# All dense tiles of layer 2 in one stage: a graph network kernel on one core

## The chip, the core and the metric

The kernel is one program on one core of a Trainium2 chip. The core has TensorE (PE, matrix products into PSUM), VectorE (DVE), ScalarE (ACT), GpSimd (POOL) and SyncE (SP), each with its own instruction stream. They meet only at semaphores. Data moves between the memory outside (HBM) and the memory on the core by DMAs that an engine issues; gathers and scatters by a list of row numbers are indirect DMAs, issued by GpSimd. The metric is the time of the kernel on the device in microseconds (us). Before the change its median of three runs is 3575.0 us (3573.22 to 3579.89).

## The reference

A graph of 100000 nodes with 64 features and 25000 edges sorted by target. First comes a network of three layers (64 to 128, 128 to 128, 128 to 64), each of this form, the first two followed by a batch normalization, a relu and, for the second, a residual:

```python
agg = segment_sum(x[src], dst) / clip(deg, 1)
h = agg @ Wl.T + x @ Wr.T + b
```

Then x1 = layernorm(x + h). Then a relational layer: each edge takes x1[src] through the matrix of its edge type (32 types), the results are averaged per target, x1 @ self_weight + bias is added, and the output is layernorm(x1 + that).

With four nodes to an edge, most nodes get no message. The kernel computes every node as if it had none ("dense tiles") and writes these rows to the output; nodes that are the target of an edge are computed again with their messages, and a last stage scatters them over the dense rows.

## The kernel before, in words

A dense tile is 512 nodes, four per partition; there are 196 of them, and the last has 160 nodes. An edge group is 512 edges, in four columns of 128; there are 49 (`E_GROUPS`). The program is a row of stages, each with its own buffers and semaphores and with a barrier between it and the next: ordering, layout, lookup, sums of layer 0, layer 0 and 1 with the statistics of the batch normalizations, then

- the stage "layer2", here the **layer-2 edge stage** (from L1891; tiles named `layer_...` in the profile): for each edge group it computes the layer-2 inputs of the source and the target rows, the messages, their sums per target (`agg2`) and the rows `u_src`, `u_dst`;
- the stage "dense", here the **gather stage** (from L2158; tiles `dense_...`): for each edge group GpSimd gathers rows of `agg2` (L2205), VectorE adds them to `ue` and normalizes (`rows`, L2258), and GpSimd scatters x1 in the order of the relation types (L2213);
- relations (from L2302) and the final stage.

**A dense tile** (`class DenseRows`, L1665) goes through four steps on TensorE. `first` (L1735, L1736) multiplies the loaded xT. ScalarE's `relu0` (L1783) follows. `second` (L1743) is one product of 512 columns, and `relu1` (L1789) and VectorE's `residual` (L1844) follow. `third` (L1753, L1757) writes the sums into one of two PSUM banks `pU`. Then two norms: ScalarE's four squares with their sums (L1795) and a root (L1803), VectorE's reciprocal and four scalings (L1850, L1853), the four squares of the result and a root on ScalarE again, and VectorE's reciprocal and product (L1860, L1864). ScalarE issues the load of a later tile's xT (L1704), SyncE stores the result (L1721). The order is written out by hand: at position d TensorE does `second(d+1)`, `first(d+2)`, `third(d)`; ScalarE does the squares of d-1, relu1 of d+1, the root of d-1, the second squares of d-2, relu0 of d+2 and the second root of d-2; VectorE does the first norm of d-1, the residual of d+1 and the second norm of d-3.

Before the change two dense tiles go with each edge group in both stages (`PER` = 2, L1663): tiles 0 to 97 in the layer-2 edge stage, tiles 98 to 195 in the gather stage.

**An edge group in the layer-2 edge stage** on TensorE: four transposes of the gathered rows (`turn_rows`, L1995), 10 products of 64 columns, seen as 20 instructions (`runs.add`, L277), two products of 512 columns into `pH1` (`second`, L2005 and L2006), four products on the carried row (`runs.carry`, L284), and the products that give messages and u of the source rows (`third`, L2021) and of the target rows (`third_t`, L2012). ScalarE copies the transposed rows (L2064) and applies two relus (L2060, L2068). VectorE compares the target numbers (`runs.select`, L262, L264), adds the residuals (L2105, L2109), keeps and scales the sums (L291, L297), and writes messages and u (L2123, L2124, L2127; L2114, L2117).

SyncE's stream per group g is, in this order: load the index list of group g+3 (L1927), load the target numbers of g+2 (L250), store agg2 (L1948), store u_src and u_dst of g+1 (L1936, L1938, which wait for VectorE), load the five tiles of g+3 (L1923 to L1932), store two dense results (L1721). GpSimd waits for the index list and gathers (L1984). Most tiles have two buffers.

In this stage `pH1` is shared: `second` of the edge rows and `second` of the dense tiles write the same PSUM bank, so they wait for each other's relu. `GroupSums` has one PSUM bank there for its sums.

**In the gather stage** GpSimd's order is gather(g+2), scatter(g). VectorE's before the change is

```python
rows(g, slot, turn, 0); rows(g, slot, turn, 1); rows(g, slot, turn, 2)
dense.vector(eng, PER * g, PER * slot, turn)
dense.vector(eng, PER * g + 1, PER * slot + 1, turn)
rows(g, slot, turn, 3)
```

Part 0 waits for the gather (L2262) and does the add and the statistics, part 3 waits for ScalarE's root (L2246) and writes x1.

## Time and profile before

| | before |
|---|---|
| median of the runs | 3575.0 us |
| span of the profiled execution | 3565.1 us |
| TensorE busy (matmuls) | 2970.5 us, 83% |
| VectorE busy | 2094.5 us, 59% |
| ScalarE busy | 1301.3 us, 37% |
| GpSimd busy | 1939.5 us, 54% |
| first load of the gather stage | 2308.33 us |
| first load of the relations stage | 2875.53 us |

The span is that of one execution, taken by the profiler. Its times are counted from the span's start. A line of a timeline gives the start, the time to the end of the last of the merged instructions, the engine, the source line, what is written and read, and in brackets how long the engine had been idle and what released it. "ACTq", "SPq" and "POOLq" are instructions of the sequencer, such as the issue of a DMA. Matmuls are pipelined: the time from one row's start to the next row's start is what a group of matmuls costs, and its own duration reaches some 0.2 us into the next. An fp32 product shows as two instructions. The clock is the share of 2.4 GHz that TensorE was granted.

### The profile page before, as it was taken

How to read it: one execution, taken by the hardware profiler on the slowest of the kernel's cores; microseconds unless marked ns; L12 is line 12 of the kernel's file. 1: busy time of each engine (PE TensorE's matmuls, PEld its weight loads, DVE VectorE, ACT ScalarE, POOL GpSimd, SP SyncE). 2: the span in 40 equal slices, each digit the busy share in tenths (PEclk: the TensorE clock that was granted, in tenths of full speed). 3: DMA queues.
4: the chain of work that ended last, by engine and by line, in shares of the span. 5: the costliest groups of instructions: out<-in, count | busy, mean ns of one | idle time of the engine just before them, and what ended most of it. 6: DMA issues, size and time to landing. Idle time of an engine off the chain costs nothing. (4 is left out here: it accounts for less than half of the span.)

```text
span 3565.1 us, 66382 instructions
## 1 busy us (share of the span) xinstructions
PE 2970.5 (83%) x15867; PEld 2287.0 (64%) x15867; DVE 2094.5 (59%) x7291; ACT 1301.3 (37%) x5067; POOL 1939.5 (54%) x2086
## 2 busy tenths in 40 slices
PE   4997799599999989969999999887777756677675
PEld 2665789466666654437888888765555534666665
DVE  4672344377777743336666666565656621777776
ACT  0000000044444444435666666576666621000000
POOL 2787676666666610002222232277777766677777
PEclk9998677799999999989999999999999955555555
DMA  4544455488888856655666666544444434222222
GB/s 149 157 114 123 121 133 132 108 192 194 192 188 195 193 152 196 191 167 152 176 171 180 180 170 176 146 81 77 82 80 81 73 103 121 74 70 74 74 71 58
DMA packets 557067, 478.19 MB, mean 134 GB/s; under 512 B 251816, under 2 KB 452865, under 8 KB 556057
## 3 DMA queue, kind: packets, MB, share of 16 engines
q1 hardware_dynamic: 463367, 373.89, 34.3%
q0 software_dynamic: 60096, 73.27, 16.0%
q10 hardware_dynamic: 33552, 30.46, 3.0%
q8 instruction: 17, 0.28, 0.0%
q14 instruction: 35, 0.29, 0.0%
HBM read 308.48 MB, written 170.09 MB: 134 GB/s over the span
## 5 line engine op out<-in xcount | busy, mean ns | idle before, releaser
L1984 POOL DMA_INDIRECT layer_A<-agg,layer_idx x196 | 194.8, 994 | 798.2 <-DMA layer_idx<-slot_home 751.5
L277 PE MATMUL final_run_sums<-final_M,final_run_R 128*128 128x64 f32 x980 | 220.5, 422 | 144.6 <-DMA final_M<-msg_by_rel,final_idx 140.3
L277 PEld LDWEIGHTS final_run_sums<-final_M,final_run_R 128*128 128x128 f32 x980 | 212.8, 331 | 157.4 <-issue 154.6
L790 POOL DMA_INDIRECT lookup_xg<-in_x,lookup_idx x196 | 233.3, 1191 | 60.1 <-issue 53.1
L1270 POOL DMA_INDIRECT layer_Z<-agg,layer_idx x196 | 187.1, 955 | 126.8 <-DVE slot_idx L1446 75.1
L2205 POOL DMA_INDIRECT dense_A<-agg,dense_idx x196 | 197.2, 1006 | 91.4 <-issue 49.4
L1041 POOL DMA_INDIRECT agg_Z<-in_x,agg_idx x196 | 192.3, 981 | 86.1 <-issue 45.9
L1753 PE MATMUL dense_pU<-U_x,dense_xT 128*128 128x256 f32 x392 | 134.7, 429 | 122.9 <-DVE dense_dh L1844 122.9
L2465 POOL DMA_INDIRECT final_M<-msg_by_rel,final_idx x196 | 199.1, 1016 | 69.8 <-issue 45.7
L2474 POOL DMA_INDIRECT out<-final_o,final_idx x196 | 198.0, 1010 | 71.4 <-issue 59.1
L1260 POOL DMA_INDIRECT layer_tab<-dst_flat,layer_tile_idx x196 | 190.4, 971 | 84.5 <-issue 44.8
L2213 POOL DMA_INDIRECT x_by_rel<-dense_x,dense_idx x196 | 193.6, 988 | 61.2 <-issue 59.1
L1302 PE MATMUL layer_pH<-layer_h0d,Wr1T 128*128 128x512 f32 x392 | 199.7, 591 | 0.5 <-DVE statD L1414 0.4
L1414 DVE BATCH_NORM_STATS2 statD<-layer_pH 128x512 f32 (+1 forms) x196 | 135.5, 691 | 97.9 <-PE layer_pH L1302 97.9
L219 ACT ACTIVATE layer_agg_out<-layer_run_kept,weight_col 128x128 f32<-128x128 f32 x196 | 78.7, 402 | 297.7 <-DVE layer_run_kept L214 295.4
L277 PE MATMUL agg_run_sums<-agg_xs,agg_run_R 128*128 128x65 f32 x980 | 149.0, 320 | 14.6 <-DVE agg_run_Q L264 9.7
L1753 PEld LDWEIGHTS dense_pU<-U_x,dense_xT 128*128 128x128 f32 x392 | 68.3, 205 | 143.3 <-DVE dense_dh L1844 140.5
L277 PEld LDWEIGHTS agg_run_sums<-agg_xs,agg_run_R 128*128 128x128 f32 x980 | 146.3, 238 | 17.8 <-DVE agg_run_Q L264 10.1
L1364 ACT ACTIVATE layer_h0d<-layer_pH,bn 128x512 f32<-128x512 f32 x196 | 149.7, 764 | 17.9 <-PE layer_pH L1296 17.7
L836 PEld LDWEIGHTS lookup_pGram<-lookup_xd 128*64 128x64 f32 x1568 | 106.8, 138 | 65.7 <-issue 65.0
L1757 PEld LDWEIGHTS dense_pU<-U_h,dense_dh 128*128 128x128 f32 (+1 forms) x784 | 133.8, 214 | 14.5 <-issue 0.9
L1608 DVE COPY bn_h<-bn_pH 128x512 f32<-128x512 f32 x49 | 33.9, 692 | 182.9 <-PE bn_pH L1560 182.9
(378 smaller groups left out, 8372.4 us busy)
## 6 DMA issues: line engine op xcount, KB each, us to landing
layer_run_dst_tile<-dst_flat SPq DMA_DIRECT2D x98, 256.0 KB
h_dst<-bn_h SPq DMA_DIRECT2D x98, 256.0 KB
lookup_xd<-in_x SPq DMA_DIRECT2D x195, 128.0 KB
layer_xd<-in_x SPq DMA_DIRECT2D x195, 128.0 KB
xT_dense<-layer_xT SPq DMA_DIRECT2D x195, 128.0 KB
agg_run_dst_tile<-dst_flat SPq DMA_DIRECT2D x49, 256.0 KB
h_src<-layer_h0e SPq DMA_DIRECT2D x49, 256.0 KB
agg<-layer_agg_out SPq DMA_DIRECT2D x49, 256.0 KB, 2.2
```

Source lines behind the costliest of these rows:

```text
L277: eng.matmul(self.place(slot, j), self.R[:, slot, self.FIRST[i] + j - i, :], message(i), start=j == 0 and i == 0, stop=False)
L790: eng.indirect_dma_start(xg[:, slot, j * IN:(j + 1) * IN], None, x, bass.IndirectOffsetOnAxis(ap=idx[:, slot, j:j + 1], axis=0))\
L1041: eng.indirect_dma_start(Z[:, slot, j, 0:IN], None, x, bass.IndirectOffsetOnAxis(ap=idx[:, slot, j:j + 1], axis=0))\
L1260: eng.indirect_dma_start(tab[:, slot, j, :], None, dst_table, bass.IndirectOffsetOnAxis(ap=tile_idx[:, slot, j:j + 1], axis=0))\
L1270: eng.indirect_dma_start(Z[:, slot, j, IN:P], None, agg0, bass.IndirectOffsetOnAxis(ap=idx[:, slot, j:j + 1], axis=0))\
L1302: eng.matmul(pH1[:, 0:w], Wr1T[:], h0d[:, slot % 2, 0:w], start=True, stop=True).then_inc(d_h1, 1)
L1753: eng.matmul(bank[:, h * 256:(h + 1) * 256], self.xT[:, slot, h * p:(h + 1) * p], U_x[:], start=True, stop=False)
L1984: eng.indirect_dma_start(A[:, slot, j, :], None, agg1, bass.IndirectOffsetOnAxis(ap=idx[:, slot, j:j + 1], axis=0))\
L2205: eng.indirect_dma_start(A[:, slot, j, :], None, agg2, bass.IndirectOffsetOnAxis(ap=idx[:, slot, 0, j:j + 1], axis=0))\
L2213: eng.indirect_dma_start(x1_by_rel, bass.IndirectOffsetOnAxis(ap=idx[:, slot, 1, j:j + 1], axis=0), x1[:, slot, j, :], None).then_inc(scat ...
L2465: eng.indirect_dma_start(M[:, slot, j, :], None, msg_by_rel, bass.IndirectOffsetOnAxis(ap=idx[:, slot, 0, j:j + 1], axis=0))\
L2474: eng.indirect_dma_start(out, bass.IndirectOffsetOnAxis(ap=idx[:, slot, 1, j:j + 1], axis=0), o[:, slot, j, :], None, bounds_check=N_NODES ...
```

## The change

All 196 dense tiles go to the gather stage, four per edge group. The layer-2 edge stage keeps its edge groups alone. There `second` no longer shares its PSUM bank and no longer waits for a dense relu, `GroupSums` gets two PSUM banks, and `third_t` comes before `third` on TensorE. In the gather stage the x1 row work is put between the four dense tiles, one or two parts at a time, and ScalarE's root for it comes ahead of the third tile instead of the second. The ring of xT has 16 places instead of 8. The diff, cut:

```diff
-        PER = 2
+        PER = 4
...
-                self.pH1 = psum("dH1") if h1_bank is None else h1_bank
+                self.pH1 = psum("dH1")
...
-            def tensor(self, eng, d, slot, turn, bank_read=None):
-
-                if bank_read and self.exists(d + 2):
-                    self.first(eng, d + 2, *later(slot, turn, 2, self.SLOTS))
-                if bank_read:
-                    bank_read()
+            def tensor(self, eng, d, slot, turn):
+
                 if self.exists(d + 1):
                     self.second(eng, d + 1, slot + 1)
-                if not bank_read and self.exists(d + 2):
+                if self.exists(d + 2):
                     self.first(eng, d + 2, *later(slot, turn, 2, self.SLOTS))
                 self.third(eng, d, slot)
...
-            runs = GroupSums(makers, dst_rows, dst_col, prev_last, OUT, banks=1)
+            runs = GroupSums(makers, dst_rows, dst_col, prev_last, OUT)
...
-            dense = DenseRows(makers, 0, 2, h1_bank=pH1)
...
-                    dense.stores(eng, g, slot)
-                dense.start_sync(eng)
...
-                    if not isinstance(g, int) or g > 0:
-                        eng.wait_ge(dense.relu_done, PER * g + 1)
...
                     runs.add(eng, g, slot, lambda i: msg[:, slot, i, :])
-                    eng.wait_ge(c_relu, g + 2)
-                    dense.tensor(eng, PER * g, PER * slot, turn)
                     if more:
                         second(g + 1, s1, t1)
                     runs.carry(eng, g, slot)
-                    dense.tensor(eng, PER * g + 1, PER * slot + 1, turn,
-                                 (lambda: eng.wait_ge(c_relu, g + 3)) if more else None)
                     if more:
+                        third_t(g + 1, s1)
                         third(g + 1, s1)
-                        third_t(g + 1, s1)
...
-                    dense.scalar(eng, PER * g, PER * slot)
-                    if more:
                         relu(g + 1, s1)
-                    dense.scalar(eng, PER * g + 1, PER * slot + 1)
...
-                    dense.vector(eng, PER * g, PER * slot, turn)
-                    if more:
                         runs.select(eng, g + 1, s1, t1)
                         residual(g + 1, s1)
...
-                    dense.vector(eng, PER * g + 1, PER * slot + 1, turn)
...
-            dense = DenseRows(makers, PER * E_GROUPS, RING)
+            dense = DenseRows(makers, RING)
...
-                        if j == 1:
+                        if j == 2:
                             eng.wait_ge(e_var, g + 1)
...
                     rows(g, slot, turn, 0)
                     rows(g, slot, turn, 1)
+                    dense.vector(eng, PER * g, PER * slot, turn)
                     rows(g, slot, turn, 2)
-                    dense.vector(eng, PER * g, PER * slot, turn)
                     dense.vector(eng, PER * g + 1, PER * slot + 1, turn)
+                    dense.vector(eng, PER * g + 2, PER * slot + 2, turn)
                     rows(g, slot, turn, 3)
+                    dense.vector(eng, PER * g + 3, PER * slot + 3, turn)
```

## Rows read from the trace of the kernel before

**Rows 1.** Windows of four stages: busy us (instructions), clock, DMA share, GB/s

```profile
420.00:640.00 220.00, 203.37 (x1383) 199.56 (x1382) 98.55 (x346) 0.00 (x0) 154.13 (x187) 0.79 0.56 135
750.00:1250.00 500.00, 479.75 (x2360) 339.22 (x2358) 370.75 (x979) 228.34 (x407) 326.86 (x366) 1.00 0.82 192
1900.00:2100.00 200.00, 200.00 (x1243) 165.09 (x1242) 134.50 (x422) 130.95 (x608) 54.60 (x56) 1.00 0.65 176
2320.00:2580.00 260.00, 199.59 (x874) 147.54 (x873) 162.57 (x733) 177.08 (x974) 189.21 (x229) 0.93 0.46 81
```

**Rows 2.** Timeline of PE in the layer-2 edge stage: start us, us, instruction, count

```profile
1909.24 1.06 PE L2021 MATMUL layer_pO<-W_msg,layer_h 128*128 128x128 f32 x8
...
1911.53 2.42 PE L277 MATMUL layer_run_sums<-layer_msg,layer_run_R 128*128 128x64 f32 x20
1913.78 1.08 PE L1743 MATMUL layer_pH<-layer_dh,Wr1T 128*128 128x512 f32 x2
...
1919.87 0.65 PE L1735 MATMUL layer_dH<-layer_xT,W_top 128*128 128x256 f32 x2
...
1923.40 1.06 PE L2021 MATMUL layer_pO<-W_msg,layer_h 128*128 128x128 f32 x8
```

**Rows 3.** Line, tile (ns min/median/max, first to last) and timeline

```profile
L2005 PE MATMUL layer_pH<-layer_h,Wr1T x98: 592/595/1193, 1604.6 to 2285.0; 128*128 128x512 f32 x98
...
2308.33 3.67 SPq L1704 DMA_DIRECT2D dense_xT<-xT_dense  x8
...
L1795 ACT ACTIVATE dense_sq<-dense_pU x392: 204/224/261, 2322.2 to 2863.7; 128x64 f32<-128x64 f32 x194, 40x64 f32<-40x64 f32 x2
...
2875.53 0.35 SPq L2320 DMA_DIRECT2D relations_idx<-weight_home  x1
```

**Rows 4.** Timeline, layer-2 edge stage (DVE, SyncE, GpSimd); gathers' landing

```profile
1896.71 0.42 DVE L2123 COPY layer_msg<-layer_pO 128x256 f32<-128x256 f32 x1
...
1898.74 0.33 SPq L1938 DMA_DIRECT2D u_dst<-layer_ut  x1
...
1901.86 0.96 SPq L1721 DMA_DIRECT2D out<-layer_o  x2
...
1903.37 0.35 SPq L1927 DMA_DIRECT2D layer_idx<-slot_home  x1
...
1908.06 0.94 POOL L1984 DMA_INDIRECT layer_A<-agg,layer_idx  x1 [9.20 <-DMA layer_idx<-slot_home]
...
1912.03 0.94 POOL L1984 DMA_INDIRECT layer_A<-agg,layer_idx  x1 [0.30 <-issue]
...
DMA to landing us min/median/max: 3.1/3.7/6.3
```

**Rows 5.** Timeline from the layer-2 matmul pair to the residual, one group

```profile
1903.15 1.02 PE L2005 MATMUL layer_pH<-layer_h,Wr1T 128*128 128x512 f32 x2
...
1904.02 1.02 PE L2006 MATMUL layer_pH<-layer_aT,Wl1T 128*128 128x512 f32 x2
...
1905.08 0.78 ACT L2068 ACTIVATE layer_h<-layer_pH,bn 128x512 f32<-128x512 f32 x1 [1.56 <-PE layer_pH L2006]
...
1905.88 0.69 DVE L2109 TENSOR_TENSOR layer_h<-layer_h 128x512 f32<-128x512 f32 x1 [0.24 <-ACT layer_h L2068]
```

**Rows 6.** Timeline of ACT in the gather stage, two dense tiles

```profile
2505.63 0.22 ACT L1795 ACTIVATE dense_sq<-dense_pU 128x64 f32<-128x64 f32 x1 [0.33 <-issue]
...
2509.30 0.23 ACT L1795 ACTIVATE dense_sq<-dense_pU 128x64 f32<-128x64 f32 x1
...
2512.79 0.29 ACT L1803 ACTIVATE dense_small<-dense_small,eps_col 128x4 f32<-128x4 f32 x1
```

**Rows 7.** Timeline of POOL in the gather stage, one group

```profile
2505.69 1.01 POOL L2205 DMA_INDIRECT dense_A<-agg,dense_idx  x1 [0.85 <-POOL dense_idx L2201]
...
2516.91 1.20 POOL L2205 DMA_INDIRECT dense_A<-agg,dense_idx  x1 [0.85 <-POOL dense_idx L2201]
```

**Rows 8.** Timeline of PE in the layer-0 sum stage at the lower clock

```profile
567.63 4.37 PE L277 MATMUL agg_run_sums<-agg_xs,agg_run_R 128*128 128x65 f32 x20
```

More of the change, by code:

```diff
@@ L1662, in gnn_program, with __init__ @@
         out_tail = out[D_GROUPS * GROUP:N_NODES].rearrange("(p q) f -> p (q f)", q=J)
-        PER = 2
+        PER = 4
         class DenseRows:
-            def __init__(self, makers, first, groups, h1_bank=None):
+            def __init__(self, makers, groups):
                 sb, psum, sem, ring = makers
                 self.SLOTS = groups * PER
-                self.first_tile, self.n = first, PER * E_GROUPS
+                self.n = PER * E_GROUPS
                 self.xT = sb("xT", [P, self.SLOTS, GROUP // 2])
@@ L1697, in rows_of @@
             def rows_of(self, d):
-                return TAIL_P if isinstance(d, int) and d + self.first_tile == D_GROUPS else P
+                return TAIL_P if isinstance(d, int) and d == D_GROUPS else P
             def load(self, eng, d, slot):
                 w = 2 * self.rows_of(d)
-                eng.dma_start(self.xT[:, slot, 0:w], at(xT_dense, d + self.first_tile)[:, 0:w])\
+                eng.dma_start(self.xT[:, slot, 0:w], at(xT_dense, d)[:, 0:w])\
                     .then_inc(self.loaded[slot], 16)
@@ L1720, in store @@
                 eng.wait_ge(self.o_done, d + 1)
-                eng.dma_start(at(out_dense, d + self.first_tile) if p == P else out_tail,
+                eng.dma_start(at(out_dense, d) if p == P else out_tail,
                               self.o[0:p, slot % 4].rearrange("p q f -> p (q f)")).then_inc(self.stored[slot % 4], 16)
@@ L1884, in finish_vector @@
                     self.vector(eng, d, d % self.SLOTS, d // self.SLOTS)
-        assert 2 * PER * E_GROUPS == D_GROUPS + 1 and 2 * PER % 4 == 0
+        assert PER * E_GROUPS == D_GROUPS + 1 and PER % 4 == 0
         with ExitStack() as ctx:
             sb, psum, sem, ring = makers = tools(nc, ctx, "layer2")
-            runs = GroupSums(makers, dst_rows, dst_col, prev_last, OUT, banks=1)
+            runs = GroupSums(makers, dst_rows, dst_col, prev_last, OUT)
             idx = sb("idx", [P, 2, J], I32)
@@ L1965, in _ @@
                 load_t(2, 0)
-                group(0, 0, 0)
-                group(1, 1, 0)
-                loop_from(eng, 2, E_GROUPS - 3, 2, group)
+                loop(eng, E_GROUPS - 3, 2, group)
                 for g in range(E_GROUPS - 3, E_GROUPS):
                     group(g, g % 2, g // 2)
-                dense.finish_sync(eng)
                 for slot in range(2):
@@ L2045, in _ @@
                 third(0, 0)
-                dense.start_tensor(eng)
-                group(0, 0, 0)
-                group(1, 1, 0)
-                loop_from(eng, 2, E_GROUPS - 3, 2, group)
-                for g in range(E_GROUPS - 3, E_GROUPS):
-                    group(g, g % 2, g // 2)
+                loop(eng, LAST, 2, group)
+                group(LAST, LAST % 2, LAST // 2)
             @block.scalar
@@ L2082, in _ @@
                 relu(0, 0)
-                dense.start_scalar(eng)
-                group(0, 0, 0)
-                group(1, 1, 0)
-                loop_from(eng, 2, E_GROUPS - 3, 2, group)
-                for g in range(E_GROUPS - 3, E_GROUPS):
-                    group(g, g % 2, g // 2)
-                dense.finish_scalar(eng)
+                loop(eng, LAST, 2, group)
+                group(LAST, LAST % 2, LAST // 2)
             @block.vector
@@ L2149, in _ @@
                 sum_e(0, 0, 0)
-                dense.start_vector(eng)
-                group(0, 0, 0)
-                group(1, 1, 0)
-                loop_from(eng, 2, LAST, 2, group)
+                loop(eng, LAST, 2, group)
                 group(LAST, LAST % 2, LAST // 2)
-                dense.finish_vector(eng)
         with ExitStack() as ctx:
             sb, psum, sem, ring = makers = tools(nc, ctx, "dense")
-            dense = DenseRows(makers, PER * E_GROUPS, RING)
+            dense = DenseRows(makers, RING)
             idx = sb("idx", [P, RING, 2, J], I32)
```

## The prediction

> **What bounds the kernel now.** I read four things in this order: the busy shares by stretch, to see which stages the change touches and which engine is full there; the order of work on the full engine; the rows that mark where the stages begin and end; and, for each stage, the chains that would be late next. The page's chain that ended last lies mostly in the final stage, which the change leaves alone, so it says nothing here.
>
> Stages are separated by barriers, so their times add up. In the stage of the layer-2 edge rows TensorE is busy for all of 200 us at the full clock (granted share 1.00, that is 2.4 GHz), VectorE for 67%, ScalarE for 65%, GpSimd for 27% [rows 1]. The first matmul of the pair at L2005 stands at 1604.6 us and the last instruction of the last pair at 2285.0, which is 0.4 us behind its first: 48 groups in 680.0 us, 14.16 us each [rows 3]. The same period is seen between the two L2021 rows, 1909.24 and 1923.40 [rows 2]. So whatever TensorE sheds here shortens the stage, until something else is late.
>
> In the stage that gathers agg2 and scatters x1, GpSimd is busy 73% of the time by its rows, but it issues eight indirect DMAs per group back to back, 0.30 us apart, and one group of them takes 2516.91 - 2505.69 = 11.22 us [rows 7]. The dense tiles keep that step: from the first squares at 2322.2 us to those of tile 97 at 2863.7, 541.5 us for 97 tiles, 5.58 us each, 11.17 us for two [rows 3]. TensorE is at 77%, ScalarE at 68%, VectorE at 63% [rows 1]. This stage is bound by the issue of DMAs on GpSimd and has idle time on the three others, which is where the change puts work. The question is whether two more tiles fit into that idle time. They don't.
>
> **The change, part by part.** *Layer-2 edge stage, TensorE.* One dense tile is L1735 at 1919.87 up to L2021 at 1923.40: 3.53 us of TensorE [rows 2]. Two leave: 14.16 - 7.06 = 7.10 us of own work per group. That is the floor by TensorE.
>
> *What is late next there.* First loop, through the messages of one group (durations from [rows 2, 4, 5]): sums L277 2.25 us (1911.53 to 1913.78), the matmul pair 0.87 + 1.02, relu L2068 0.78, residual L2109 0.69, L2021 1.06, copy L2123 0.42, and about 0.25 of handoffs (0.04 from matmul to relu, 0.02 from relu to residual, the other three estimated alike or a little more) = 7.34 us. Second loop, through the gather. SyncE is in order: the index list of group g+3 goes out only after the loads that follow the end of VectorE's group g-1. Call the store of u_dst at 1898.74 time 0. With the `out` stores gone, the index load moves from 1903.37 to where these stores start, 1901.86, so +3.12. GpSimd starts 4.69 us after its issue (1903.37 to 1908.06), the fourth gather 3.97 later (1912.03), and it lands 3.7 after that: +15.5 us [rows 4]. Then the group's own pass: four transposes (some 0.6), 7.34 less the copy and its handoffs (6.8), and VectorE's five operations from copy to the u_dst store, 1896.71 to 1898.74, 2.03: 9.4 us. The loop is 24.9 us for three groups, 8.3 us each. It has two soft terms. The 4.69 us is partly a wait behind the loads issued just before and would shrink toward the 3 us or so that such a small load needs alone (an estimate; nothing here shows it alone), giving 7.7. The landing ranges up to 6.3 us [rows 4], and gathers will now overlap the next burst of loads, giving 27.5 / 3 = 9.2. I take 8.7 us, a little above the middle, because all transfers except those of the dense tiles now fall into 61% of the time. The bounds are 7.3 and 9.2.
>
> *DVE, ACT and POOL in that stage* shed the dense tiles' instructions too, or keep 5.2 us of four gathers, and are all far below 8.7. The transfers of a group are 2.49 MB now (176 GB/s x 14.16 us) [rows 1]. Two tiles of 128 KB in and 128 KB out leave, 0.52 MB, so 1.97 MB remain, 226 GB/s at 8.7 us. The rows hold no stretch of this rate; that is a rival below.
>
> *Sum for the stage.* 48 x (14.16 - 8.7) = 262 us. The end shrinks as well: from the last L2005 (2284.6) to the next stage's first load (2308.33) are 23.7 us, with dense tiles and their last stores in it [rows 3]; without them the pass of one group (9 us with sums and means), a store and the barrier make some 14.5. Another 9 us: **271 us saved**.
>
> *Gather stage, ScalarE.* One dense tile on it is four squares with their reads, a relu, a root, four squares, a relu, a root and one DMA issue. Where it doesn't wait, the step from one tile's first square to the next is 3.67 us (2505.63 to 2509.30), and the next tile is 3.78 to the end of its last root (2512.79 + 0.29), 3.88 with the 0.1 before the following square [rows 6]. The mean is 3.77. Four tiles and the group's own root (0.22) are 15.3 us, against 11.2 of GpSimd and 4 x 3.53 = 14.1 of TensorE. VectorE's whole load of now, doubled, is 2 x 0.63 x 11.17 = 14.0 us [rows 1], and that is too much by the part that isn't dense. So **ScalarE becomes the bound** by 1.2 us, with TensorE next. The gathers, which VectorE now waits for at the head of each group, come free: GpSimd needs 11.2 of 15.3 us and runs ahead, so their cost falls to nothing. If that cover were gone it would cost what it does now, and the stage would still be at 15.3. Splitting the x1 row work into single positions between tiles costs nothing in sum; the longest piece in front of a tile is the add, four statistics and four aggregates, some 1.6 us, and between two tiles VectorE has about 3.77 - 2.3 = 1.5 us free. SyncE has four stores instead of two in front of each load of ue, over 15 us: no cost. At the start it issues 8 more loads, 0.46 us each (3.67 / 8), so ue comes 3.7 us later, at about the time the gathers land: nothing, or up to 4 us.
>
> *Sum for the stage.* Before: 2308.33 to 2875.53, 567.2 us [rows 3]. After: 13.9 us to the first squares, 196 x 3.77 = 739, 49 x 0.22 = 11, and 10 from the last squares to the next stage, which is now 11.8: 774 us. **207 us added.** With 3.67 per tile it is 187, with 3.88 it is 228.
>
> *Together.* The profiled execution takes 3565.1 us. 3565.1 - 271 + 207 = 3501, and the median of the runs is 9.9 us over that span, so **3511 us**, 1.8% faster. With 8.3 us per group it is 3492, with 9.2 us 3535.
>
> **Rivals.** *A: the short loop decides.* If the indices land early and nothing queues, the period is 7.34 us and the stage saves 48 x 6.82 + 9 = 336: 3446. Against it stands the denser traffic.
>
> *B: transfers cap the edge stage.* The busiest long stretch moves 192 GB/s at a DMA share of 0.82 [rows 1]. If that were all there is, 1.97 MB need 10.26 us, the stage saves 196 us, and the kernel is at 3586, or at no change if ScalarE's tiles take 3.72. Against it: in that stretch TensorE is busy 96%, so it is TensorE's rate and not shown to be the DMA's. In a sentence of its own: the Trainium skill (Perfetto Trace Analysis, Engine Utilization) gives 358 GB/s of HBM per core as full, by which 1.97 MB would take 5.5 us and B would fall; no stretch in the rows comes near it.
>
> *C: the gather stage is dearer.* ScalarE waits for TensorE, which waits for ScalarE's relu, by another 0.2 us a tile: 3550.
>
> *D, the slower one: TensorE's clock falls in the edge stage.* Now that TensorE is always busy there, the clock stays at 1.00. At 7.1 of 8.7 us it has gaps, and its work is largely of short matmuls. The layer-0 sum stage has the same sums and gaps, and its clock is 0.79 on average, so it spends 42% of its time at 1.2 GHz [rows 1]; 20 matmuls of L277 take 4.37 us there against 2.42 [rows 2, 8]. A group of 7.1 us of TensorE becomes about 13.5. The change breaks even at a period of 10.0 us, that is with about 37% of the time at the lower clock. As in the layer-0 stage, it would come out near even (3584); with two thirds at the lower clock the period is 11.4 and the kernel takes 3640, and were it never at the full one, 3741. Against D: at the lower clock TensorE would be busy all the time, as in the rows of the layer-0 stage before its clock returns, and the 512-column pair and the 128-column matmuls make this stage fuller than that one. The Trainium skill (TensorE: Matmul & The Clock Gate, HAM oscillation) warns that a loop with waits for DMA between its matmuls has its clock lowered again each time; by that rule D is what happens here. The gather stage speaks half for it: with waits of its own it is granted 0.93.
>
> **How the numbers follow.** Chances: forecast (8.2 to 9.3 us and 3.67 to 3.88) 0.50, A 0.12, B 0.13, C 0.10, D 0.15. The forecast's own range is 3470 to 3550. The range of 8 in 10 takes in A, B, C and the mild part of D: 3440 to 3605. About 0.2%, 7 us, is what a measurement can tell from no change: faster by more, forecast, A, C and a little of B, 0.74; same, half of B and the mildest of D, 0.08; slower, the rest of B and D, 0.18.
>
> **What the profile after would show.** Right: L2005 rows some 8.7 us apart; TensorE short of full in that stage, waiting at L1995 for layer_A, with a clock near 1.00; in the gather stage, ScalarE full, its tiles 3.8 us apart, L2263 waiting for nothing, and GpSimd's L2213 waiting for x1. Wrong: a clock well below 1 in the edge stage (D), loads rather than gathers as the longest waits (B), or ScalarE in the gather stage waiting for matmuls (C). What would make it wrong most of all is the edge stage's period: each 0.1 us of it is 4.8 us of the total, and each 0.05 us of a dense tile is 9.8.

## The result and the profile after

The kernel after takes 3621.22 us (median of four runs, 3612.48 to 3624.13), the kernel before on the same chip 3576.68 (3573.22 to 3579.89). The ratio is 1.0123, with a 95% interval of 1.0107 to 1.0138: slower by 1.2%. Forecast were 3511 us and 1.8% faster, with a range up to 3605.

The windows of the four stages, as in [rows 1]:

```profile
420.00:640.00 220.00, 206.86 (x1366) 204.64 (x1365) 99.62 (x344) 0.00 (x0) 154.02 (x187) 0.75 0.58 135
750.00:1250.00 500.00, 477.63 (x2347) 337.41 (x2346) 368.08 (x968) 226.66 (x404) 325.68 (x364) 1.00 0.84 190
1900.00:2100.00 200.00, 168.31 (x1002) 139.25 (x1002) 103.38 (x270) 40.34 (x58) 73.50 (x73) 0.83 0.75 187
2320.00:2580.00 260.00, 241.49 (x1158) 184.95 (x1157) 178.22 (x757) 231.92 (x1304) 136.13 (x161) 0.99 0.38 89
```

In the edge stage (third line) TensorE is no longer full, 168 of 200 us, and its clock is down to 0.83. In the gather stage (fourth) TensorE and ScalarE are at 93% and 89%, and GpSimd has gone from 73% to 52%. The lines and first loads that answer to [rows 3] (from the views of L1993 and L1791, and the timeline of SyncE):

```profile
L1993 PE MATMUL layer_pH<-layer_h,Wr1T x98: 592/648/1194, 1611.8 to 2116.6; 128*128 128x512 f32 x98
2129.81 5.57 SPq L1704 DMA_DIRECT2D dense_xT<-xT_dense  x12
L1791 ACT ACTIVATE dense_sq<-dense_pU x784: 200/224/263, 2146.0 to 2921.7; 128x64 f32<-128x64 f32 x195, 40x64 f32<-40x64 f32 x1
2931.88 0.36 SPq L2287 DMA_DIRECT2D relations_idx<-weight_home  x1
```

The gather stage takes 2931.88 - 2129.81 = 802.1 us and took 567.2. The edge stage, from the end of the stage ahead of it to the gather stage's first load, takes 533.9 us and took 722.2; it is read so in every trace below. Three more traces have the same code in this stage (runs 3, 4 and 5): 536.0, 526.3 and 534.5 us, so 10 us there is scatter. The gather stage with the same code takes 800.4 to 805.7 us in eight traces. So one stage gives 188 us (271 forecast) and the other takes 235 (207 forecast): +47 us, and the medians differ by 44.5. Of the 57 us between the two spans (3565.1 and 3622.4) the other 10 lie ahead of both stages, where the code is the same: that part ends at 1586.1 us in the trace of before, and between 1589.3 and 1596.3 in those of all other kernels here. The medians of the runs don't show them, so they are taken for scatter.

The edge stage in the timeline, at every step of the loop through index list and gather, with what answers to [rows 2] and [rows 4] (SyncE, GpSimd, TensorE):

```profile
1858.42 1.12 PE L1985 MATMUL layer_pA<-ident,layer_A 128*128 128x128 f32 x4 [3.71 <-DMA layer_A<-agg,layer_idx]
1859.33 4.37 PE L277 MATMUL layer_run_sums<-layer_msg,layer_run_R 128*128 128x64 f32 x20
1863.49 2.02 PE L1993 MATMUL layer_pH<-layer_h,Wr1T 128*128 128x512 f32 x2
...
1869.93 0.60 PE L1985 MATMUL layer_pA<-ident,layer_A 128*128 128x128 f32 x4
1870.78 2.44 PE L277 MATMUL layer_run_sums<-layer_msg,layer_run_R 128*128 128x64 f32 x20 [0.26 <-DVE layer_msg L2095]
...
1872.16 0.33 SPq L1933 DMA_DIRECT2D u_dst<-layer_ut  x1
...
1876.18 0.33 SPq L1922 DMA_DIRECT2D layer_idx<-slot_home  x1
...
1877.59 0.60 PE L1985 MATMUL layer_pA<-ident,layer_A 128*128 128x128 f32 x4
...
1880.31 1.00 POOL L1974 DMA_INDIRECT layer_A<-agg,layer_idx  x1 [8.15 <-DMA layer_idx<-slot_home]
...
1884.15 0.95 POOL L1974 DMA_INDIRECT layer_A<-agg,layer_idx  x1 [0.30 <-issue]
...
1889.39 1.11 PE L1985 MATMUL layer_pA<-ident,layer_A 128*128 128x128 f32 x4 [3.99 <-DMA layer_A<-agg,layer_idx]
```

Four rows of transposes make one lap: 1858.42, 1869.93, 1877.59 and 1889.39, so steps of 11.5, 7.7 and 11.8 us, 31.0 in all. The lap repeats through the stage and its mean makes 10.5 us a group. The 7.7 is the loop through the messages, forecast at 7.34. Once a lap TensorE waits for the gathers, some 4 us in these two; its clock falls in that pause, from 1.00 to 0.50 (1.2 GHz), and the pass behind it is slow: the sums at L277 take 4.37 us where the next take 2.44, as in [rows 8], and the pair at L1993 2.02 where it takes 1.02 [rows 5]. Windows of that pass, its first 8 us and the whole up to the store of u_dst:

```profile
1858.42:1866.42 8.00, 8.00 (x28) 6.45 (x29) 2.33 (x6) 1.30 (x2) 2.79 (x3) 0.50 0.93 192
1858.42:1872.16 13.74, 13.48 (x68) 11.19 (x69) 5.43 (x14) 3.37 (x5) 6.91 (x7) 0.67 0.68 136
```

The waits of the stage, 1700 to 2050 us (engine, line, waited for: us, times, longest):

```profile
POOL layer_A L1974 <- DMA layer_idx<-slot_home: 182.2, 33, 9.6
PE layer_pA L1985 <- DMA layer_A<-agg,layer_idx: 55.0, 12, 6.5
```

The gather stage, ScalarE's timeline over a tile and the step that follows, as in [rows 6]:

```profile
2516.72 0.22 ACT L1791 ACTIVATE dense_sq<-dense_pU 128x64 f32<-128x64 f32 x1
...
2520.28 0.34 ACTq L1704 DMA_DIRECT2D dense_xT<-xT_dense  x1
2520.67 0.23 ACT L1791 ACTIVATE dense_sq<-dense_pU 128x64 f32<-128x64 f32 x1 [0.37 <-issue]
...
2526.41 0.34 ACTq L1704 DMA_DIRECT2D dense_xT<-xT_dense  x1
2526.80 0.23 ACT L1791 ACTIVATE dense_sq<-dense_pU 128x64 f32<-128x64 f32 x1 [2.55 <-issue]
```

One tile takes 2520.67 - 2516.72 = 3.95 us, the next 6.13, with 2.55 us in which ScalarE waits for nothing that the profile shows. Over the stage, counted from the first of the second squares (those of `dense_y`) of each tile, the median step is 3.89 us; nine steps, every sixteenth, are 5.9 to 6.2. Sixteen tiles are one turn of the loop of four groups. The stage's waits, 2250 to 2850 us:

```profile
POOL x_by_rel L2178 <- DVE dense_x L2247: 181.7, 37, 8.6
...
PEld dense_dH L1743 <- ACT dense_dh L1779: 54.9, 110, 2.6
ACT dense_sq L1791 <- issue: 54.6, 114, 2.6
```

GpSimd now waits for x1, so gathers and scatters are hidden as forecast; TensorE waits for ScalarE's first relu ahead of the 512-column product.

### The profile page after: what moved, and what is told of

Read it like the earlier page. It is cut to its first block and busy times, and to the rows that moved or that the text cites. A ratio compares the mean times of both kernels' runs of the same rounds, so it can differ in the third digit from the quotient of the medians.

```text
span 3622.4 us, 66058 instructions
## 1 busy us (share of the span) xinstructions
PE 3044.0 (84%) x15867; PEld 2341.4 (65%) x15867; DVE 2096.3 (58%) x7291; ACT 1293.5 (36%) x5067; POOL 1952.0 (54%) x2086
## 5 line engine op out<-in xcount | busy, mean ns | idle before, releaser
L277 PE MATMUL final_run_sums<-final_M,final_run_R 128*128 128x64 f32 x980 | 220.6, 422 | 146.4 <-DMA final_M<-msg_by_rel,final_idx 142.2
L277 PEld LDWEIGHTS final_run_sums<-final_M,final_run_R 128*128 128x128 f32 x980 | 212.8, 331 | 159.2 <-issue 156.1
L1743 PE MATMUL dense_dH<-dense_dh,Wr1T 128*128 128x512 f32 x392 | 223.0, 651 | 47.3 <-ACT dense_dh L1779 36.3
L1757 PEld LDWEIGHTS dense_pU<-U_h,dense_dh 128*128 128x128 f32 x1568 | 236.5, 191 | 20.6
L1757 PE MATMUL dense_pU<-U_h,dense_dh 128*128 128x128 f32 x1568 | 238.1, 274 | 0.0
L1753 PE MATMUL dense_pU<-U_x,dense_xT 128*128 128x256 f32 (+1 forms) x784 | 234.2, 381 | 0.6 <-DVE dense_dh L1840 0.6
L1791 ACT ACTIVATE dense_sq<-dense_y 128x64 f32<-128x64 f32 (+1 forms) x784 | 190.3, 258 | 0.0
L1791 ACT ACTIVATE dense_sq<-dense_pU 128x64 f32<-128x64 f32 (+1 forms) x784 | 164.3, 224 | 68.7 <-issue 60.8
L1849 DVE SCALAR_TENSOR_TENSOR dense_y<-dense_pU,dense_small,biasC_row 128x64 f32<-128x64 f32 (+1 forms) x784 | 168.5, 277 | 7.0
L277 PE MATMUL agg_run_sums<-agg_xs,agg_run_R 128*128 128x65 f32 x980 | 153.5, 326 | 13.6 <-DVE agg_run_Q L264 9.4
```

The lines of the kernel that those rows point to most:

```text
L277: eng.matmul(self.place(slot, j), self.R[:, slot, self.FIRST[i] + j - i, :], message(i), start=j == 0 and i == 0, stop=False)
L1743: eng.matmul(self.pH1[:, 0:w], Wr1T[:], self.h0[:, slot % 4, 0:w], start=True, stop=True)\
L1753: eng.matmul(bank[:, h * 256:(h + 1) * 256], self.xT[:, slot, h * p:(h + 1) * p], U_x[:], start=True, stop=False)
L1757: ins = eng.matmul(bank[:, q * P:(q + 1) * P], self.h2[:, slot % 2, (2 * k + h) * p:(2 * k + h + 1) * p], U_h[:], start=False, stop=k == 1)
L1791: ins = eng.activation(junk[0:p, slot % 2, q, :], rows[:, q, :], ACT.Square, accum_out=sums[0:p, slot % 4, q:q + 1])
```

## The experiments

Each run tells a theory from a rival. Where no ratio is given, the time is that of one execution. Diffs are against the kernel after. All use the kernel after's stages outside of what is shown.

**1. The index list without a DMA.** GpSimd copies it from the list that lies in the core's memory, and SyncE loads no list. The copy waits for nothing but the transposes two groups back, no longer for SyncE's stores and loads in between:

```diff
-                    eng.wait_ge(i_loaded[slot], 16 * turn + 16)
+                    if not isinstance(h, int) or h >= 2:
+                        eng.wait_ge(s_A, h - 1)
+                    eng.tensor_copy(idx[:, slot, :], cols(slot_idx, h * J, J)).then_inc(i_copied, 1)
+                    eng.wait_ge(i_copied, h + 1)
                     eng.sem_inc(s_begun, 1)
```

> The changed kernel, but in the layer-2 edge stage GpSimd copies each group's index list from the tile slot_idx on the core, as the gather stage does, instead of waiting for a load of slot_home that SyncE issues behind the tile loads. Theory L (the loop list load, gather, transposes over three groups sets the period; the clock falls only in its stall): the pattern of 9.5, 7.65 and 14 us goes, every group takes 7.7 to 8.2 us (10.5 on average now), the clock there goes from 0.82 to over 0.95, the stage from 534 us to about 405, the kernel to about 3490. Theory D (the clock falls by itself because TensorE has gaps and short matmuls): the clock stays near 0.82 and the period over 9.5 us. Theory B (transfers cap the stage at about 190 GB/s): the period stays above 10 us and the DMA share at 0.76.

3524.0 us. The edge stage falls from 533.9 to 442.6 us, 8.65 us a group, with the gather stage unchanged (800.8). The loop through SyncE's list was the cause of the edge stage's miss: without it the stage is below the 451 us forecast, though above the 405 of theory L. What is left above 7.65 us is uneven, 7.6 to 12.3 us. Windows of this run, and its waits from 1700 to 2000 us:

```profile
1800.00:2000.00 200.00, 181.68 (x1184) 150.28 (x1184) 121.71 (x318) 49.39 (x69) 98.63 (x114) 0.94 0.90 223
```

```profile
ACT layer_h2t L2036 <- DMA layer_xt<-x_dst: 67.6, 31, 5.4
```

The stage now moves 223 GB/s, so 192 was no cap, but ScalarE waits for the loads of the target rows, up to 5.4 us.

**2. One matmul more.** A 512-column product per group, its sum never read, ahead of the transposes, where TensorE waits:

```diff
+                    for k in range(1):
+                        eng.matmul(pFill[:], Wr1T[:], Wl1T[:].unsqueeze(1).to_broadcast([P, J, P]), start=True, stop=True)
                     if more:
                         turn_rows(g + 1, s1, t1)
```

> The changed kernel with one matmul of 512 columns more per group on TensorE (0.86 us, into a PSUM bank that nobody reads), ahead of the transposes of the layer-2 edge stage. It adds work and changes no wait. Theory D (the clock is the cause of the long groups): the clock goes toward 1.00 and all groups take about 8.5 us, with no wait for layer_A. Theory L (the gather loop is): the clock rises, but every third group still waits 2 us or more for layer_A; a lap of three groups goes from 31.3 us to 27 to 29, so about 9.3 us per group, less than now although there is more work.

3611.38 us, edge stage 526.8, clock 0.89 over the stage. Most pauses were still 2 to 5 us long and the clock still fell in them; but in the laps in which it stayed at 1.00 the lap was 28 us. TensorE did 42 us more of work and the stage was not longer; the 7 us by which it was shorter are within the 526 to 536 us of the same code without the matmul. Run 12 takes this up.

**3. The xT loads of the gather stage issued by SyncE** in place of ScalarE:

```diff
-                    if self.exists(d - 1 + self.SLOTS):
-                        self.load(eng, d - 1 + self.SLOTS, (slot - 1) % self.SLOTS)
...
                         self.store(eng, d - 4, s)
+                        if self.exists(d - 4 + self.SLOTS):
+                            self.load(eng, d - 4 + self.SLOTS, (s - 4) % self.SLOTS)
```

> The changed kernel, but the loads of xT in the gather stage are issued by SyncE behind the store of an older tile and not by ScalarE ahead of its squares. Theory S (each issue keeps ScalarE idle for 0.28 us, the part of a tile that the sum had missed): a dense tile goes from 3.88 us to about 3.65, where TensorE's own 3.6 is next, and the stage loses 40 to 47 us. Rival (the step is set by the round ScalarE relu, TensorE product of 512 columns, ScalarE relu): it stays at 3.85 or more.

3599.66 us, gather stage 781.4 (-20.7), median step 3.80. That is half of what theory S expected: the issue costs 0.09 us a tile, and the step at a loop turn is 5.4 instead of 6.1 us.

**4. Eight groups per turn of the gather stage's loops** in place of four.

```diff
-                loop_from(eng, RING, E_GROUPS - 3, RING, group)
+                loop_by_two(eng, RING, E_GROUPS - 3, RING, group)
```

> The changed kernel with eight edge groups instead of four per turn of the gather stage's loops, on all engines. Every 16 tiles one step takes 6.1 us instead of 3.9. Theory T (it is the turn of the loop, with new instructions to fetch): it is seen every 32 tiles, and the stage is 10 to 15 us shorter. Rival (something that recurs with the ring of 16 buffers): every 16 tiles still, same time.

3595.33 us, gather stage 788.7 (-13.4); the edge stage, whose code is the same, has 8 of the other 13 us. The long steps are now four, of 5.9 to 6.1 us and thirty-two tiles apart, and nowhere between but one of 5.7. So the long step belongs to the loop's turn and costs some 2.2 us each time.

**5. The first relu ahead of the second squares**, on top of run 3, in ScalarE's order of a tile:

```diff
+                if self.exists(d + 2):
+                    self.relu0(eng, d + 2, slot + 2)
                 if self.exists(d - 2):
                     p, s = self.rows_of(d - 2), slot + 2
                     eng.wait_ge(self.y_done, d + 1)
                     self.squares(eng, d - 2, s, self.n2, self.y[0:p, s % 4], self.sq2, self.sum2)
-                if self.exists(d + 2):
-                    self.relu0(eng, d + 2, slot + 2)
```

> The kernel after, with the tile loads issued by SyncE as in the run with that one change (3599.66 us, gather stage 781.4 us, median step from tile to tile 3.80 us), and ScalarE's first relu of tile d+2 moved ahead of the four second squares of tile d-2. Theory: the step is set by a round, first relu, 512-column product on TensorE, second relu, and not by any engine's own work (TensorE 3.53 us a tile); taken four squares earlier, the relu gives the product its time under the squares, so the median step falls to 3.60 to 3.65 us, the gather stage by 30 to 35 us to about 748 us, the kernel to about 3567 us. Rival: ScalarE's own instructions fill the step; then the order does not matter, the step stays at 3.80 and the kernel at 3600.

3577.55 us, gather stage 759.7 (-21.7 against run 3), median step 3.61. The waits of run 3, then of run 5, 2250 to 2750 us:

```profile
PEld dense_dH L1745 <- ACT dense_dh L1781: 35.8, 95, 1.9
ACT dense_dh L1787 <- PE dense_dH L1745: 21.1, 88, 0.3
```

```profile
PEld dense_dH L1745 <- ACT dense_dh L1781: 22.2, 9, 2.6
```

In run 3 each side waited for the other in two tiles of three; in run 5 the second wait is gone from the list and the first is left at nine steps, the loop's turns. The step was set by the round relu, product, relu. That is rival C's mechanism, at 0.19 us a tile. The stage gained less than the 30 to 35 us expected: its nine loop turns went back up from 5.4 to 6.1 us (6 us), and some steps close behind a turn are 4.1 to 4.5 us.

**6. The list by copy, and small loads of the target rows.**

```diff
+                    n = 1 if isinstance(h, int) and h < 2 else 4
+                    for to, a in ((h0t, h0_dst), (h1t, h1_dst), (xt, x_dst)):
+                        w = to.shape[-1] // n
+                        eng.dma_start(to[:, slot, 0:w], at(a, h)[:, 0:w]).then_inc(t_loaded[slot], 16)
```

> The kernel with GpSimd copying the index list from the list in the core's memory (3524.0 us, edge stage 442.6 us, 8.65 us a group), and the three loads of the destination rows cut to a quarter of their columns from the third group on; the other three quarters of these rows are stale, so that the destination rows of u are not the reference's. Theory T: what is left above loop 1 (7.65 us) is waiting for transfers, 8.65 us a group coming from bursts of loads; with about a third of the stage's bytes gone the groups go at 7.5 to 7.8 us, the edge stage falls by 40 to 55 us to about 395 us and the kernel to about 3477 us. Rival G: the gathers' own issue and landing set the long groups, which the loads do not touch: edge stage 435 to 445 us, kernel 3520 us.

3489.21 us, edge stage 401.9, 7.77 us a group, clock 1.00. With the list and the bytes gone, the loop through the messages is all that is left (7.65 us). What held run 1 back were these loads.

**7. The four repairs together** (runs 1, 3, 4 and 5), all dense tiles in the gather stage.

> All dense tiles in the gather stage as in the kernel after, with four repairs: the index list copied on GpSimd, the tile loads issued by SyncE, the first relu ahead of the second squares, and eight groups per turn of the loop. If the repairs add up: edge stage 443 us, gather stage 802 less 21, 13 and 30, so 738 us, the kernel 3463 us, 0.968 of the kernel before. Rival: relu order does nothing: gather stage 768 us, kernel 3493 us. If the repairs overlap (the gather stage bounded by TensorE's 3.53 us a tile, 196 times, so 692 us) it can not fall below 3417 us.

3484.63 us, ratio 0.9733 (0.9711 to 0.9754). Gather stage 744.6, as the sum has it to 7 us; edge stage 456.5, 14 us worse than in run 1 from the same code, with more groups of 10 to 12 us. This trace is of the slowest of four executions (3470.20 to 3485.86 us), and what made these groups long was not found.

**8. One tile with each group in the edge stage, three in the gather stage**, with the four repairs. The edge stage shares its PSUM bank with that tile again, and `third` and the single bank of `GroupSums` are as in the kernel before.

```diff
+            dense = DenseRows(makers, 4, 1, 0, h1_bank=pH1)
...
-            dense = DenseRows(makers, RING)
+            dense = DenseRows(makers, RING, PER, E_GROUPS)
```

> The four repairs, and one dense tile per group in the edge stage, three in the gather stage, in place of none and four. Edge stage: TensorE's own work, 7.1 us a group and 3.5 us for the tile, is then above the loops through lists and gathers (8.65 us), so 10.6 to 11.0 us a group, 535 to 555 us. Gather stage: three tiles at 3.65 to 3.80 us, 11.0 to 11.4 us a group, near GpSimd's eight issues, so 555 to 580 us. The sum with 1590 us before and 690 us behind: 3370 to 3415 us. Rival: with so little room on each engine the tiles collide with the gathers' and scatters' waits, 12 us a group in the gather stage: 3440 us, no better than all four tiles with the repairs.

3399.59 us, ratio 0.9504 (0.9488 to 0.9520): the fastest kernel here. Windows of its two stages:

```profile
1800.00:2000.00 200.00, 200.00 (x1333) 168.75 (x1332) 138.51 (x419) 109.85 (x440) 89.09 (x96) 1.00 0.82 212
2250.00:2500.00 250.00, 239.53 (x1179) 188.24 (x1178) 193.74 (x849) 236.73 (x1324) 183.43 (x212) 0.99 0.49 102
```

In the edge stage TensorE is full, every group takes 10.5 us, the clock never falls, and the gathers are hidden (540.7 us). The gather stage has TensorE, ScalarE and GpSimd at 96, 95 and 73%, at 579.6 us only 12 more than before, with one more tile in each group.

**9. Small loads alone**, the list by DMA as in the kernel after (the edit of run 6 without that of run 1).

> The kernel after with nothing else than the three loads of the destination rows cut to a quarter of their columns from the third group on (the other three quarters are stale, so that the destination rows of u are not the reference's); the index list still comes by a DMA of SyncE. Theory B: the list takes 7.3 us instead of the 4.7 us of the prediction because it stands behind the bursts of tile loads; with these cut it takes some 4.7 us, a lap of three groups the predicted 24.9 us (8.3 us a group), the edge stage 410 to 435 us and the kernel about 3510 us. Rival C: the list's path through SyncE, the DMA and GpSimd is long by itself when groups go by faster: laps stay above 29 us, edge stage above 490 us, kernel above 3575 us.

3575.63 us, edge stage 495.2, laps of 28.9 us in the mean. These are rival C's numbers, or at their edge. Fewer bytes still gave 39 us, more than the scatter of 10, but 99 to 124 were expected. The 7.3 us of the expectation was a reading on a group whose wait was hidden, not on the lap; on the groups for which TensorE waits, the list took 4.5 us in the kernel after and 3.5 here (table below).

**10. One and three tiles without any repair.**

> One dense tile per group in the edge stage and three in the gather stage, without any of the four repairs. Edge stage: TensorE's work for one tile makes 10.5 us a group, as with the repairs; three groups take 31.5 us, and the lap through list and gather took 31.3 us in the kernel after, behind denser bursts, so it should just hide: 540 to 565 us. Gather stage: three tiles at 3.89 us, with 1.0 for the loop turn, 579.6 plus 147 times 0.28 and a few loop turns of 2: 620 us (610 to 635). Kernel 3445 to 3480 us: most of what is gained over the kernel before is the placement, not the repairs. Rival: the lists' wait is still there, 11.5 us a group: edge stage 580 us, kernel 3490 to 3500 us.

3448.03 us (3436.18 to 3462.5), ratio 0.9629 (0.9608 to 0.9651). The profiled run, the slowest of the four, has an edge stage of 589.6 us: runs of 10.5 us a group, broken by groups of 12 to 13.9, so the lap through the list, which has 31.5 us here, doesn't always fit. The rival was right for the edge stage; the gather stage (586.9) is better than expected, with no step from tile to tile above 5 us: the turns of the loop are hidden. Run 8 gains 175 us over the kernel before; 128 of them come from the placement alone.

**11. The four repairs on the kernel before.**

> The kernel before (two dense tiles in each stage) with the four repairs. Its edge stage goes at TensorE's own 14.1 us a group and its gather stage at 11.6 us a group with ScalarE busy for 8 of them, so nothing that the repairs shorten ends last: 3560 to 3580 us. Rival: the gather stage's 11.6 us are waits of ScalarE and of the loop's turn after all, and the stage falls by 20 us or more: below 3555 us.

3578.65 us, ratio 1.0007 (0.9998 to 1.0017): no change clear of noise. Both of its stages end on something else: edge stage 718.3 us with TensorE full, gather stage 573.7 with GpSimd's eight issues.

**12. Two matmuls more** per group (the edit of run 2 with `range(2)`).

> The kernel after with two 512-column matmuls per group ahead of the transposes, where TensorE waits for the gathers; their sums are never read. One of them made 3611.38 us and left the lap of three groups at 31 us, but in the laps in which the granted clock stayed at 1.00 (groups 12 to 14 of that run: 10.1, 10.0 and 8.3 us) the lap was 28.4 us, and the pass of a group from its transposes to the store of u_dst took 9.2 us in place of 13.5. TensorE's own work becomes 7.1 + 2 x 0.86 = 8.8 us a group. Theory K: the pause of 4 us before the transposes lets the clock fall, and that costs 4.1 us on the loop through list and gather; with the pause all but filled the clock stays, laps are 27 to 28.5 us (9.0 to 9.5 a group), the edge stage 450 to 475 us and the kernel 3540 to 3565 us, faster although TensorE does 84 us more of work. Rival: transfers hold the laps at 31 us whatever the clock, so that the filler gives nothing: edge stage 525 us or more, kernel 3610 us.

3595.52 us, ratio to before 1.0052 (1.0036 to 1.0069), so 26 us less than the kernel after, although TensorE has 84 us more of work; edge stage 510.1, clock 0.97. The stage is below the 526 to 536 us of the same code without the matmuls, by 16 to 26 us. The sign is theory K's, the size is less than half of it. One lap of this run:

```profile
1744.45 0.65 PE L1986 MATMUL layer_pA<-ident,layer_A 128*128 128x128 f32 x4 [1.48 <-DMA layer_A<-agg,layer_idx]
...
1753.88 0.33 SPq L1934 DMA_DIRECT2D u_dst<-layer_ut  x1
1756.91 0.33 SPq L1923 DMA_DIRECT2D layer_idx<-slot_home  x1
1762.64 0.94 POOL L1975 DMA_INDIRECT layer_A<-agg,layer_idx  x1 [4.22 <-DMA layer_idx<-slot_home]
1766.71 1.24 POOL L1975 DMA_INDIRECT layer_A<-agg,layer_idx  x1 [0.30 <-issue]
1772.41 0.66 PE L1986 MATMUL layer_pA<-ident,layer_A 128*128 128x128 f32 x4 [0.48 <-DMA layer_A<-agg,layer_idx]
```

The pass to the store of u_dst is 9.4 us at the full clock (13.7 in the kernel after, 1858.42 to 1872.16), but the list now takes 5.7 us. Kept busy, the groups come denser, and the list's term is longer (6.1 us in the mean, table below). With small loads as well it is 5.0 (run 14), so the loads are a part of that; the rest was not tried.

**13 and 14. Small loads with one and with two matmuls more.**

> The small loads of the destination rows (three quarters of these rows stale, so that the destination rows of u are not the reference's) and one 512-column matmul per group ahead of the transposes, on the kernel after; the index list by DMA. Small loads alone took the edge stage from 533.9 to 495.2 us and left the clock falling (0.86), with the list's 3.3 us and the slow pass's 13.0 on the loop. Theory M (two causes, the bursts of loads and the falling clock, and no third): with both gone the lap is the predicted one or less, 3.4 + 3.5 + 4.1 + 5.4 + 9.2 = 25.6 us, 8.5 us a group, TensorE's own work 7.96 us; edge stage 415 to 435 us, kernel 3495 to 3515 us. Rival N: the clock still falls as soon as TensorE waits 2 us, and the stage stays above 460 us, kernel above 3540.

> The same with two such matmuls. TensorE's own work is 8.9 us a group, above the 8.5 of the loop through list and gather, so by theory M TensorE is full, every group takes 8.9 to 9.0 us, the clock is 1.00, the edge stage 445 to 455 us and the kernel 3525 to 3535 us. Rival O: something else than bursts and clock delays the gathers; groups of 10 us and more remain and the stage is above 470 us.

3574.61 us (edge stage 487.1, clock 0.91) and 3571.85 us (483.5, clock 0.97). In run 14 most groups take TensorE's own 8.9 us; at groups 13, 17, 21 and 25 the transposes start 6.6 to 6.9 us after the fourth gather's issue and the step is 10.4 to 10.7, with TensorE waiting some 1.5 us. The longest landings of the other traces are on such groups too, one past a multiple of four: 7.2 to 7.8 us at 9, 21, 33 and 45 in the kernel after, 6.9 to 7.8 at 5, 9, 17, 21, 37 and 41 in run 12. The rivals were nearer: there is a third cause in the landing of the gathers. What delays these groups was not found.

## Why the prediction was wrong, step by step

*What bounded the kernel before* held. TensorE's own time per group shows in run 8, 10.5 us with one tile; 14.16 - 3.53 = 10.63. The end of the edge stage shrank as forecast. Run 11 confirms both bounds.

*The step that failed* is the second loop of the edge stage, 24.9 us a lap and 8.7 us a group, and in it above all the term of the group's own pass, 9.4 us. The measured terms are means over the laps that end at groups 8 to 43 with TensorE idle for 0.4 us or more, from start to start of the same kinds of rows as those shown:

| us | forecast | after | two fillers | small loads |
|---|---|---|---|---|
| store of u_dst to list | 3.12 | 3.37 | 3.31 | 3.31 |
| list to first gather | 4.69 | 4.46 | 6.06 | 3.47 |
| first to fourth gather | 3.97 | 4.32 | 4.07 | 4.20 |
| fourth gather to transposes | 3.7 | 5.66 | 6.33 | 5.42 |
| transposes to store of u_dst | 9.4 | 13.70 | 9.62 | 12.53 |
| lap | 24.9 | 31.5 | 29.4 | 28.9 |
| clock in that pass | | 0.67 | 0.98 | 0.76 |
| laps | | 12 | 16 | 14 |

Of the 6.6 us missing, 4.3 are the pass at the lower clock, 2.0 the landing of the gathers, 0.3 the rest. The list's own term was right, and so was the pass at the full clock: 9.4 us in run 12. These are shares of the measured lap, not gains to be had: in run 12 the pass gave back 4.1 us and the lap became 2.1 shorter, as list and landing took longer. I had priced the pass from rows in which TensorE is never idle and then put it into a loop that makes it idle once a lap; the falling clock was a rival beside the forecast, priced on TensorE's total work (7.1 us becoming 13.5), and not a term of this loop. It needs no saturation: TensorE is busy 84% of the time, and what counts is that the slow pass lies on the lap. Rival D gave break-even at 10.0 us a group; with 10.5 it happened, at a clock of 0.83 where D took the 0.79 of the layer-0 stage. It had a chance of 0.15. Against D I had held that this stage is fuller than that one. By the windows it isn't: TensorE is busy 84% of this one and 94% of the layer-0 stage. The rule that the prediction cited (the Trainium skill, TensorE: Matmul & The Clock Gate, HAM oscillation) the trace bears out here: behind all 12 waits, 3.6 to 6.5 us long, the clock of the pass is 0.64 to 0.72.

The landing was taken at 3.7 us, the median over all four gathers of a group [rows 4]. But the transposes wait for the fourth, and that one lands late already in the kernel before. Of the four issued from 1908.06 to 1912.03 us the first and the last (the last figure of each line is us from issue to landing):

```profile
layer_A<-agg,layer_idx POOLq DMA_INDIRECT x1, 3.4
layer_A<-agg,layer_idx POOLq DMA_INDIRECT x1, 5.7
```

Over the groups 8 to 43 whose landings that trace holds (18 of them), the median is 3.3 us for the first and 5.8 for the fourth. So these 2.0 us are a misread row, not the denser stage. With 5.7 the lap is 26.9 us, 9.0 a group, still within the 9.2 that I had allowed; it is the slow pass that leads out of the range. 48 groups by (10.5 - 8.7) are 86 us; the stage missed by 83.

*Rival B* fell as a cap of 192 GB/s: run 1 moves 223. That loads hold groups back, runs 6 and 9 show (41 and 39 us). The 358 GB/s of the Trainium skill (Perfetto Trace Analysis, Engine Utilization) is passed in an earlier stage, in the trace of before too, where zeros are written to HBM at 423 GB/s:

```profile
40.00:50.00 10.00, 9.42 (x24) 3.81 (x25) 2.37 (x13) 1.76 (x3) 0.00 (x0) 1.00 1.01 423
```

In the edge stage no stretch of 200 us goes above 226. *Rival A*, 7.34 us, is what run 6 comes near (7.77) once list and loads are out of the way.

*The gather stage*: GpSimd hidden, VectorE hidden, the ends of the stage (16.2 us to the first squares for 13.9, 10.2 behind for 10) right. ScalarE's 3.77 us and 0.22 for its own root, 3.83 a tile, came out as 3.89. That is C's mechanism in part: run 3 and run 5 show 0.09 for the load's issue and 0.19 for the round through TensorE, part of which was already in the 3.77 taken from a stretch of before. Not foreseen at all was the turn of the loop: nine of them, 6.07 us in place of 3.83, are 20 us; in the kernel before the same turns lay behind GpSimd. Some 10 us are the step, 20 the turns, less a little elsewhere: 28 us, 802 for 774.

Together: 83 and 28 us are the 111 between a gain of 64 by the stage sums and a loss of 47.

## What to carry to other kernels

When work is taken from a full engine, the loop that comes next will run with that engine pausing; price its pass at the clock it has behind a pause, and ask whether that pass lies on the loop. When a step waits for the last of several transfers, take the row of the last one, not the median over all. Leave the stage enough work to stay full: here leaving none of the four tiles in it cost 1.2%, leaving one gained 3.7% without any repair and 5.0% with the loops repaired, while the same repairs on a kernel whose stages end elsewhere gave nothing. A cost that is hidden before a change (a loop's turn, a DMA issue on the busy engine, a small index list behind large loads) must be looked up again for the engine that will be the bound.

## What the runs showed of the hardware

- A product whose result nobody reads made the kernel faster: two per group, 84 us of TensorE's time, took 16 to 26 us off the stage (run 12), as pauses of 4.6 us in the mean became 1.3 and the clock of the pass behind them 0.95 instead of 0.67.
- Of four indirect gathers issued 1.2 to 1.5 us apart, the first lands 3.3 us after its issue and the fourth 5.8 (medians, kernel before).
- A turn of a loop whose body holds 16 dense tiles costs the engines 2.2 us in which nothing in the profile releases them, and half as many turns gave 13 us back (run 4). Why it costs this was not tried.
- A DMA issued by ScalarE leaves it idle for 0.28 to 0.37 us; moved to SyncE it gave 0.09 us a tile (run 3); in that run TensorE and ScalarE wait for each other in two tiles of three.
- A DMA share of 0.9 did not bound the stage in run 6, where TensorE's messages loop sets the pace:

```profile
1800.00:1960.00 160.00, 153.09 (x1074) 128.17 (x1075) 110.48 (x286) 45.04 (x62) 92.17 (x103) 1.00 0.91 188
```

With the target rows' loads at 512 and 256 bytes per partition in place of 2048 and 1024, it moves fewer bytes at the same share as run 1 (223 GB/s at 0.90).
